# Modulation summed on TensorE, sixteen resident tiles of x, evictions on ScalarE, and a quarter of the values computed inside the attention

## Chip, cores and metric

The program runs on the 8 cores of one Trainium2 chip. Each core computes one batch element of 2048 rows by 1024 columns, and no core waits for another. The metric is the time in microseconds (us) of the slowest core.

## What is computed

```
mod = (silu(c) @ wmod).reshape(8, 6, 1, -1)          # wmod: 1024 x 6144
sa, ca, ga, sb, cb, gb = mod[:, 0] ... mod[:, 5]
ga, gb = sign(g) * max(|g|, 0.25)                    # both gates
h = layernorm(x) * (1 + ca) + sa
x = x + ga * attention(layernorm(h) * gamma + beta)  # 16 heads of 64, softmax, Wo
h = layernorm(x) * (1 + cb) + sb
x = x + gb * ternary_linear(int8_rounded(h))         # 1024 x 1024
```

The projections q, k and v, the scores, and the product with Wo run in bf16. wmod, c and x are float32.

## The kernel before, in words

Everything is one hand-written program: five instruction streams (TensorE, VectorE, ScalarE, GpSimd, SyncE), each executed in order, with semaphores between them. SyncE issues the plain DMAs and the DMA transposes on one queue (q1 in the profile), GpSimd issues the DMAs that cast float32 to bf16 on another (q0).

**First stage.** SyncE loads the first 2048 columns of wmod (the parts sa and ca) in eight chunks of 128 rows into three buffers `wst`. VectorE scales each chunk by silu(c), one number per partition, and adds it into `acc` (lines 459 to 467). TensorE then multiplies `acc` by a matrix of ones in float32 (line 740), which sums over the partitions and repeats the result in all of them. ScalarE writes `ca1` = 1 + ca, VectorE copies `sa`.

A loop over groups of two row tiles follows. On VectorE it does `bn_stats` (L474) and `bn_aggr`, the step x = (x - mean) * ca1 (L496), and the step x = x * rstd + sa (L512), which also gives the row sums. ScalarE squares the tile with a row sum (L378), takes the roots, and writes the second layer norm's result `yr` in bf16 (L370) into three buffers. SyncE transposes each `yr` tile into `x2T` (L218). Buffers `xt` hold 8 tiles of x; the load of tile i + 8 is issued behind the transpose of tile i (L221). After every fourth tile VectorE applies gamma and beta to 512 columns of `x2T` in place (L530) and signals `s_x2`. On that signal TensorE computes k and q of heads 0 and 1 for these 512 rows (L761; q for the first two blocks only) and the values of four row tiles in two halves of 512 columns, `value_unit` (L750; 32 units of 8 matmuls in all). VectorE copies k and q out of PSUM and squares them (L540 to L548), ScalarE copies the values. A matmul with ones (L774) sums the squares and VectorE takes the maxima (L519, L522), from which the guard of the exponent is formed. The last four value units lie behind the first two score blocks.

**Attention.** 64 steps h, each with 8 score blocks: a pair of score matmuls on the two halves of the array (L798, L799), one exponential of 128x1024 on ScalarE (L410), two matmuls with the values into bank 6 (L808). Each step also has `fill(h)`, 8 matmuls (L826) into bank 7 that project q or k of a later head pair, the sum of their squares (L836), and on VectorE the output `head_out` (L571, L572), the maximum, the eviction, half a reciprocal (L578) and sometimes the product L583. Four more parts of the modulation are summed on VectorE by `mod_sum`, one chunk in each of the steps 8 to 39 (L590, L594). They are spread over the partitions by a float32 matmul into bank 7 (`spread`, L848) in the steps of the table `SPREAD`, and the gate arithmetic follows on VectorE (L599 to L603). The ternary weights are decoded in steps 42 to 49 (L675, L678).

**Last stage.** Per row tile: the product with Wo, the residual, the layer norm, the rounding, and the ternary product.

Of the kernel before, what the change touches and what calls it, by code (L numbers as in the profile page):

```python
# [5 lines left out]
F32 = mybir.dt.float32  # L6
# [6 lines left out]
D = 1024  # L13
# [11 lines left out]
def build_nc():  # L25
# [25 lines left out]
    xt = sb("xt", [128, 8, D], F32, 32)  # L51
# [4 lines left out]
    wst = sb("wst", [128, 3, 2 * D], F32, 88)  # L56
# [14 lines left out]
    acc = sb("acc", [128, 2 * D], F32, 160)  # L71
# [7 lines left out]
    sq = sb("sq", [128, 512], BF16, 206.5)  # L79
# [31 lines left out]
    bst = small("bst", [128, 2, 2, 6], F32)  # L111
    mv1 = small("mv1", [128, 2, 2, 2], F32)
    lv1 = small("lv1", [128, 2, 2], F32)
    r1 = small("r1", [128, 2, 2], F32)
# [23 lines left out]
    assert cur[0] <= 206.5 * KB, cur[0] / KB  # L138
# [9 lines left out]
    d_w = [sem(f"d_w{i}") for i in range(3)]  # L148
    d_x = [sem(f"d_x{i}") for i in range(8)]
# [12 lines left out]
    s_e, s_const, s_one, s_acc, s_mod = sem("e"), sem("const"), sem("one"), sem("acc"), sem("mod")  # L162
    s_ca, s_sa = sem("ca"), sem("sa")
# [29 lines left out]
    def norms_before(u):  # L193
# [4 lines left out]
    PART = {1: 5, 2: 2, 3: 4, 4: 3}  # L198

    SPREAD = {16: (1, 0, 0), 17: (2, 0, 1), 18: (3, 0, 2), 24: (4, 1, 0), 25: (5, 1, 1),  # L200
              32: (6, 0, 0), 33: (7, 0, 1), 40: (8, 1, 0), 41: (9, 1, 1)}

    with nc.Block() as blk:

        @blk.sync
        def _(sy):
            sy.dma_start(cT[:, :], c_h.rearrange("o (k p) -> p (o k)", p=128),
                         allow_slow_non_contiguous=True).then_inc(d_c, 16)
            for i in range(8):
# [70 lines left out]
        def _(g):  # L280
# [6 lines left out]
            def load_qk(p):  # L287
                for w, wh in enumerate((wq_h, wk_h)):
# [4 lines left out]
            g.wait_ge(d_x[0], 16)  # L293
# [6 lines left out]
            g.memset(vt0[:, :, :, 64:128], 1.0)  # L300
            g.wait_ge(s_acc, 8)
# [11 lines left out]
            g.wait_ge(s_vp, 32)  # L313
            g.dma_start(gbias[:, :], fb_h.partition_broadcast(128)).then_inc(d_fb, 16)
            for p in range(6):
                if p == 4:
# [3 lines left out]
                if 1 <= p < 5:  # L320
                    for kc in range(4):
                        mod_load(PART[p], kc, 8 * (p - 1) + kc)

                g.wait_ge(s_fp, 8 * p + 2)
                load_qk(p + 2)
                if 1 <= p < 5:
                    for kc in range(4, 8):
                        mod_load(PART[p], kc, 8 * (p - 1) + kc)

# [13 lines left out]
        def _(a):  # L343
# [4 lines left out]
            a.wait_ge(s_mod, 1)  # L348
            a.activation(ca1[:, :], bank2(2), AF.Identity, bias=onec[:, 0:1]).then_inc(s_ca, 1)
            for it in range(12):  # L350
                if it < 8:
                    g = it
                    a.wait_ge(s_v1, g + 1)
                    a.activation(lv1[:, g % 2, :], mv1[:, g % 2, :, 1], AF.Ln, bias=epsc[:, 0:1])
                    a.drain()
                    a.activation(r1[:, g % 2, :], lv1[:, g % 2, :], AF.Exp, scale=-0.5
                                 ).then_inc(s_r1, 1)
                if 1 <= it < 9:
                    g = it - 1
                    a.wait_ge(s_v2, g + 1)  # L360
                    a.activation(lv2[:, 2 * g:2 * g + 2], va2[:, 2 * g:2 * g + 2], AF.Ln,
                                 bias=epsc[:, 0:1])
                    a.drain()
                    a.activation(r2[:, 2 * g:2 * g + 2], lv2[:, 2 * g:2 * g + 2], AF.Exp,
                                 scale=-0.5).then_inc(s_r2, 1)
                    a.wait_ge(s_n2, g + 1)
                    for i in (2 * g, 2 * g + 1):
                        if i >= 3:
                            a.wait_ge(d_t[i % 3], 16 * (i // 3))
                        a.activation(yr[:, i % 3, :], xt[:, i % 8, :], AF.Identity,  # L370
                                     bias=nm2[:, i:i + 1], scale=r2[:, i:i + 1]).then_inc(s_y, 1)
# [590 lines left out]
```

## Time and profile before

| | |
|---|---|
| median of 3 runs | 879.36 us (878.16 to 880.79) |
| the profiled execution: its time | 878.58 us |
| its slowest core: span | 877.0 us (the cores: 869.5 to 877.0) |
| mean granted TensorE clock, by core | 0.955 to 0.962 |
| TensorE busy | 716.5 us (82%) |
| ScalarE busy | 667.3 us (76%) |
| VectorE busy | 611.4 us (70%) |
| HBM | 60.31 MB read, 8.39 MB written |

The span is read in three stretches. Up to about 164 us the first stage runs and no engine is busy throughout. From there to 729 us the attention runs, with TensorE and ScalarE both busy nearly all the time. The rest is the last stage. A share of busy time over the whole span says little, since the three stretches have different limits; the rows below are taken stretch by stretch.

### The profile page before, as it was taken

To read this page: it belongs to the slowest core of one execution; us is meant where nothing else is said; L and a number is where in the kernel's file an instruction comes from. 1 tells how busy PE (TensorE), PEld (TensorE's weight loads), DVE (VectorE), ACT (ScalarE), POOL (GpSimd) and SP (SyncE) were. 2 spreads that over 40 slices of the span, in tenths; PEclk is the share of its full clock that TensorE was granted. 3 is DMA by queue.
4 is the path that set the end of the run, shared out by engine and by line. 5 is a ranking of instruction groups with operands and counts; after the bars stand their busy time and mean duration, and the time that the engine had idled before them with its cause. 6 is when DMAs were issued, how large, how long until landed. Compare 5 with 4: busy or idle time off the path is not lost.

```text
span 877.0 us, 12077 instructions; the slowest of 8 cores (869.5 to 877.0 us)
## 1 busy us (share of the span) xinstructions
PE 716.5 (82%) x3366; PEld 247.5 (28%) x3432; DVE 611.4 (70%) x911; ACT 667.3 (76%) x815; POOL 86.9 (10%) x86
## 2 busy tenths in 40 slices
PE   0204669999999989998989999999998777879877
PEld 0001224323222323322322322332332223334332
DVE  3599872246577788787767776787565656788885
ACT  0046464599999998999998999999999993555452
POOL 1220000010010010001011000000000001322331
PEclk9965789999999999999999999999999899989999
DMA  7997352040042234224235212212002241345434
GB/s 230 312 183 197 85 73 46 31 84 10 13 87 79 64 83 84 81 68 79 85 108 106 58 37 37 46 34 56 10 16 93 66 142 42 91 149 176 151 90 167
DMA packets 84096, 79.96 MB, mean 91 GB/s; under 512 B 63168, under 2 KB 71360, under 8 KB 83008
## 3 DMA queue, kind: packets, MB, share of 16 engines
q1 hardware_dynamic: 59024, 50.35, 20.9%
q0 software_dynamic: 25008, 28.85, 15.1%
q8 instruction: 29, 0.48, 0.2%
q14 instruction: 35, 0.29, 0.1%
HBM read 60.31 MB, written 8.39 MB: 78 GB/s over the span
## 4 chain that ended last, share of the span: by engine, by line
PE 59%; DVE 16%; issue 9%; ACT 9%; DMA 5%; DVEq 1%; ACTq 1%; SPq 0%; POOL 0%; POOLq 0%
PE PS L808 22%; PE PS L798 15%; PE PS L826 11%; PE PS L750 5%; ACT pr L410 5%; DMA wst<-wmod 4%; PE PS L836 2%; DVE x L697 2%; DVE hr L727 2%; DVE hr L730 2%; ACT jkb L425 2%; PE PS L924 2%; DVE bst L474 1%; DVE acc L466 1%; PE PS L740 1%
## 5 line engine op out<-in xcount | busy, mean ns | idle before, releaser
L410 ACT ACTIVATE pr<-PS,negB 128x1024 bf16<-128x1024 f32 x512 | 524.4, 1122 | 18.1 <-PE PS L799 17.2
L808 PE MATMUL PS<-pr,vt 128*128 128x512 bf16 x987 | 249.2, 384 | 6.0 <-issue 5.8
L808 PEld LDWEIGHTS PS<-pr,vt 128*128 128x128 bf16 x1024 | 85.9, 98 | 160.6 <-issue 86.2
L826 PE MATMUL PS<-x2T,wqk 128*128 128x512 bf16 x452 | 126.1, 379 | 4.4 <-issue 2.0
L571 DVE COPY ot<-PS 64x512 f32<-64x512 f32 x64 | 44.1, 689 | 103.2 <-PE PS L808 102.4
L578 DVE RECIPROCAL rt<-rt 128x256 f32<-128x256 f32 x64 | 111.6, 1745 | 0.3
L798 PE MATMUL PS<-q_st,k_st 64*128 64x512 bf16 x256 | 76.5, 379 | 17.7 <-ACT pr L410 16.2
L798 PE MATMUL PS<-q_sw,k_sw 64*128 64x512 bf16 x256 | 78.0, 385 | 8.4 <-ACT pr L410 8.3
L799 PE MATMUL PS<-q_st,k_st 64*128 64x512 bf16 x256 | 78.3, 386 | 0.0
L799 PE MATMUL PS<-q_sw,k_sw 64*128 64x512 bf16 x256 | 77.1, 381 | 0.0
L924 PE MATMUL PS<-wtf,qT 128*128 128x512 bf16 x251 | 61.0, 397 | 17.1 <-DVE x L704 16.9
L750 PE MATMUL PS<-wv,x2T 128*128 128x512 bf16 x252 | 61.3, 403 | 14.6 <-ACT vt L387 14.2
L908 PE MATMUL PS<-wop,attn 128*128 128x512 bf16 x251 | 58.9, 386 | 8.8 <-DVE x L697 8.5
L425 ACT ACTIVATE jkb<-x 128x1024 bf16<-128x1024 f32 x16 | 16.9, 1057 | 55.5 <-DVE x L697 55.5
L826 PEld LDWEIGHTS PS<-x2T,wqk 128*128 128x128 bf16 x464 | 40.1, 97 | 62.0 <-issue 27.9
L339 POOL TENSOR_TENSOR x<-x,gbias 128x1024 f32<-128x1024 f32 x16 | 37.7, 2354 | 122.0 <-DVE hr L730 122.0
L309 POOL DMA_DIRECT2D wst<-wmod x32 | 17.8, 557 | 278.2 <-DVE macc L594 195.9
L572 DVE COPY rt<-PS 64x512 f32<-64x512 f32 x64 | 44.1, 689 | 0.9
L761 PE MATMUL PS<-x2T,wqk 128*128 128x512 bf16 x46 | 13.8, 455 | 33.6 <-DVE x2T L530 33.5
L924 PEld LDWEIGHTS PS<-wtf,qT 128*128 128x128 bf16 x256 | 25.2, 101 | 52.4 <-issue 26.9
L750 PEld LDWEIGHTS PS<-wv,x2T 128*128 128x128 bf16 x256 | 26.1, 103 | 48.9 <-issue 22.4
L740 PE MATMUL PS<-acc,onesf 128*128 128x512 f32 x8 | 5.8, 892 | 38.9 <-DVE acc L466 38.9
(117 smaller groups left out, 740.9 us busy)
## 6 DMA issues: line engine op xcount, KB each, us to landing
wst<-wmod POOLq DMA_DIRECT2D x32, 512.0 KB, 4.1
wst<-wmod SPq DMA_DIRECT2D x8, 1024.0 KB, 8.7
xt<-x SPq DMA_DIRECT2D x16, 512.0 KB, 8.5
xr<-x SPq DMA_DIRECT2D x16, 512.0 KB, 3.3
out<-x SPq DMA_DIRECT2D x16, 512.0 KB, 3.2
q_sw<-q_st SPq DMA_DIRECT2D x64, 64.0 KB, 2.0
wos<-wo POOLq DMA_DIRECT2D x8, 512.0 KB, 4.7
wqk<-wq POOLq DMA_DIRECT2D x8, 256.0 KB, 6.4
```

Of the source, the lines that this page charges most:

```text
L339: g.tensor_tensor(x1[:, k % 7, :], x1[:, k % 7, :], gbias[:, :], ALU.add).then_inc(s_xg, 1)
L410: a.activation(pr[:, s % 7, :], bank2(2 * (s % 3)), AF.Exp, bias=negB[:, 4 * (p % 2) + qb:4 * (p % 2) + qb + 1], scale=0.125).then_inc(s_e ...
L571: v.tensor_copy(ot[val, o, :], PS[val, 6, :])
L572: v.tensor_copy(rt[val, o, :], PS[den, 6, :]).then_inc(s_o, 1)
L578: v.reciprocal(rt[:, n % 2, c], rt[:, n % 2, c])
L750: ins = t.matmul(PS[:, bank, :], x2T[:, k, i * 128:(i + 1) * 128], wvh[:, k, :], start=(k == 0), stop=(k == FC - 1))
L798: t.matmul(PS[:, b, :], ke, qe, start=True, stop=True)
L799: t.matmul(PS[:, b + 1, :], ko, qo, start=True, stop=True, tile_position=(64, 0)).then_inc(s_qk, 1)
L808: ins = t.matmul(PS[:, 6, :], vt[:, j + 8 * h, p % 4, m], pr[:, s % 7, c], start=(j == 0 and h == 0), stop=(j == 7 and h == 1))
L826: ins = t.matmul(PS[:, 7, :], wqk[:, up % 2, w, k, :], x2T[:, k, ub * 512:(ub + 1) * 512], start=(k == 0), stop=(k == 7))
L908: ins = t.matmul(PS[:, 2 * (k % 2) + c, :], attn[:, d, k * 128:(k + 1) * 128], wop[:, d, c * 512:(c + 1) * 512], start=(d == 0), stop=(d = ...
L924: ins = t.matmul(PS[:, 4 + 2 * (i % 2) + c, :], qT[:, i % 4, f, :], wtf[:, f, c * 512:(c + 1) * 512], start=(f == 0), stop=(f == FC - 1))
```

## The change

1. `acc` and its VectorE sum go. VectorE writes `scb`, eight 128x128 matrices that hold silu(c) of a chunk repeated in all columns. wmod is loaded in sixteen chunks of 128x1024 into four buffers, first the eight of ca and then the eight of sa. TensorE multiplies each chunk by its `scb` matrix in float32, two matmuls of 512 columns a chunk, accumulating in PSUM. ScalarE writes both `ca1` and `sa`.
2. Every tile of x has a buffer of its own. Tiles 0 to 3 are loaded before wmod. Tiles 4 to 15 are issued right behind the last chunk of wmod, and no load stands between the transposes. GpSimd issues Wq, Wk and the first half of Wv after the sixth chunk was multiplied, and the second half after the fourteenth.
3. The VectorE loop runs two groups ahead with its statistics and its first step (functions `stats` and `scale`). The k and q evictions and squares move to ScalarE. `gain` (gamma and beta) comes one step earlier, and the last block is split in two.
4. Of the value units, 24 stay in the first stage. The second half of the columns of tiles 8 to 15 is computed in steps 0 to 15 of the attention by `values`: 8 matmuls of 256 columns a step into bank 7, copied out by VectorE.
5. `mod_sum` moves from steps 8 to 39 to steps 18 to 43 and 48 to 55; `SPREAD` moves from steps 16 to 41 to steps 32 to 57.

The diff, cut to its core:

```diff
-    xt = sb("xt", [128, 8, D], F32, 32)
+    xt = [sb(f"xt{i}", [128, D], F32, 88 + 4 * i if i < 6 else 32 + 4 * (i - 6) if i < 14 else
+             (132, 148)[i - 14]) for i in range(NT)]
-    PART = {1: 5, 2: 2, 3: 4, 4: 3}
-    SPREAD = {16: (1, 0, 0), 17: (2, 0, 1), 18: (3, 0, 2), 24: (4, 1, 0), 25: (5, 1, 1),
-              32: (6, 0, 0), 33: (7, 0, 1), 40: (8, 1, 0), 41: (9, 1, 1)}
+    PART = ((5, 18, 0), (2, 26, 1), (4, 36, 0), (3, 48, 0))
+    SPREAD = {32: (1, 0, 0), 33: (2, 0, 1), 34: (3, 0, 2), 35: (4, 1, 0), 36: (5, 1, 1),
+              44: (6, 0, 0), 45: (7, 0, 1), 56: (8, 0, 0), 57: (9, 0, 1)}
 # SyncE
+            for i in range(4):
+                load_x(i)
+            for n in range(16):
+                if n >= 4:
+                    sy.wait_ge(s_acc, n - 3)
+                c = slice(D, 2 * D) if n < 8 else slice(0, D)
+                sy.dma_start(wst[n % 4][:, :], wm_h[n % 8 * 128:(n % 8 + 1) * 128, c]
+                             ).then_inc(d_w[n % 4], 16)
+            for i in range(4, NT):
+                load_x(i)
             for i in range(NT):
                 sy.wait_ge(s_y, i + 1)
                 sy.dma_start_transpose(x2T[:, :, i * 128:(i + 1) * 128], yr[:, i % 3, :]
                                        ).then_inc(d_t[i % 3], 16)
-                if i < 8:
-                    sy.dma_start(xt[:, i, :], x_h[(i + 8) * 128:(i + 9) * 128, :]
-                                 ).then_inc(d_x[i], 16)
 # GpSimd
+            g.wait_ge(s_acc, 6)
             load_qk(0)
             g.dma_start(wv[:, :, :], wv_h[:, 0:512].rearrange("(k r) c -> r k c", r=128)
                         ).then_inc(d_v[0], 16)
+            g.wait_ge(s_acc, 14)
             g.dma_start(wv2[:, :, :], wv_h[:, 512:1024].rearrange("(k r) c -> r k c", r=128)
                         ).then_inc(d_v[1], 16)
 # ScalarE
+                if it >= 3 and it % 2 == 1:
+                    ...
+                        a.wait_ge(s_kqp, n + j + 1)
+                        a.activation(st[:, 0, c], PS[:, j, :], AF.Copy).then_inc(s_kqe, 1)
+                        if b > 0:
+                            a.wait_ge(s_np, n)
+                        a.activation(sqp[:, j, :], PS[:, j, :], AF.Square).then_inc(s_sqr, 1)
 # VectorE
+            stats(0)
+            stats(1)
+            v.wait_ge(s_ca, 1)
+            scale(0)
+            scale(1)
+            v.wait_ge(d_gb, 32)
+            v.wait_ge(s_sa, 1)
+            for it in range(10):
                 if it < 8:
+                    v.wait_ge(s_r1, it + 1)
...
+                if it + 2 < 8:
+                    stats(it + 2)
...
+                if it + 2 < 8:
+                    scale(it + 2)
...
+                if it in (2, 4, 6):
+                    b = (it - 2) // 2
+                    gain(b, slice(b * 512, b * 512 + 512), True)
+                if it == 7:
+                    gain(3, slice(1536, 1792), False)
+                if it == 8:
+                    gain(3, slice(1792, 2048), True)
 # TensorE
+            for n in range(16):
+                t.wait_ge(d_w[n % 4], 16 * (n // 4 + 1))
+                for c in range(2):
+                    ins = t.matmul(PS[:, 2 * (n // 8) + c, :], scb[:, n % 8, :],
+                                   wst[n % 4][:, c * 512:(c + 1) * 512],
+                                   start=(n % 8 == 0), stop=(n % 8 == 7))
+                ins.then_inc(s_acc, 1)
...
+            def values(h, ks):
+                if h >= 16:
+                    return
+                i, c = 8 + h % 8, slice(256 * (h // 8), 256 * (h // 8) + 256)
+                for k in ks:
+                    if k == 0:
+                        t.wait_ge(s_fe, h + 1)
+                    ins = t.matmul(PS[:, 7, 0:256], x2T[:, k, i * 128:(i + 1) * 128], wv2[:, k, c],
+                                   start=(k == 0), stop=(k == 7))
+                if ks[-1] == 7:
+                    ins.then_inc(s_vp, 1)
...
                     for s in range(8 * h, 8 * h + 3):
                         pv(s)
+                    values(h, range(0, 4))
                 else:
+                    values(h, range(4, 8))
                     spread(h)
                     for s in range(8 * h + 3, 8 * h + 6):
                         pv(s)
```

In the program, SyncE's queue around the last chunk of wmod (`wst`), the loads of x (`xt`) and the first transposes reads like this before:

```order
L212 DMA wst_53<-wmod 128x2048 x8
L215 DMA xt_48<-x 128x1024 x8
L218 DMA_TRANSPOSE x2T_43<-yr_73 128x8x128
L221 DMA xt_48<-x 128x1024
L218 DMA_TRANSPOSE x2T_43<-yr_73 128x8x128
L221 DMA xt_48<-x 128x1024
```

and at the same place now, with one buffer name for each tile:

```order
L220 DMA wst2_85<-wmod 128x1024
L220 DMA wst3_86<-wmod 128x1024
L212 DMA xt4_56<-x 128x1024
L212 DMA xt5_57<-x 128x1024
...
L212 DMA xt14_66<-x 128x1024
L212 DMA xt15_67<-x 128x1024
L226 DMA_TRANSPOSE x2T_43<-yr_91 128x8x128 x16
```

Twelve loads of x now stand ahead of the first transpose where eight stood, and the other eight no longer alternate with the transposes.

On TensorE, step 0 of the attention from the second group of `fill` matmuls (`wqk`) on reads like this before (`pr` is the exponentials, `vt` the values, L798 and L799 the scores):

```order
L826 MATMUL PS<-x2T,wqk 128x512 x5
L798 MATMUL PS<-q_st,k_st 128x512
L799 MATMUL PS<-q_sw,k_sw 128x512
L798 MATMUL PS<-q_st,k_st 128x512
L799 MATMUL PS<-q_sw,k_sw 128x512
L808 MATMUL PS<-pr,vt_49 128x512 x6
L798 MATMUL PS<-q_sw,k_sw 128x512
L799 MATMUL PS<-q_st,k_st 128x512
L798 MATMUL PS<-q_sw,k_sw 128x512
L799 MATMUL PS<-q_st,k_st 128x512
L808 MATMUL PS<-pr,vt_49 128x512 x6
```

and now:

```order
L856 MATMUL PS<-x2T,wqk 128x512 x5
L826 MATMUL PS<-q_st,k_st 128x512
L827 MATMUL PS<-q_sw,k_sw 128x512
L826 MATMUL PS<-q_st,k_st 128x512
L827 MATMUL PS<-q_sw,k_sw 128x512
L836 MATMUL PS<-pr,vt_48 128x512 x6
L877 MATMUL PS<-wv_97,x2T 128x256 x4
L826 MATMUL PS<-q_sw,k_sw 128x512
L827 MATMUL PS<-q_st,k_st 128x512
L826 MATMUL PS<-q_sw,k_sw 128x512
L827 MATMUL PS<-q_st,k_st 128x512
L877 MATMUL PS<-wv_97,x2T 128x256 x4
```

Two groups of four matmuls of 256 columns (L877) were put into the step, one behind the first value products and one behind the next scores.

## Rows read from the trace of the kernel before

**Rows 1.** The page: the span, and the costliest group of instructions.

```profile
span 877.0 us, 12077 instructions; the slowest of 8 cores (869.5 to 877.0 us)
...
L410 ACT ACTIVATE pr<-PS,negB 128x1024 bf16<-128x1024 f32 x512 | 524.4, 1122 | 18.1 <-PE PS L799 17.2
```

**Rows 2.** Chain that ended last: start us, us, what.

```profile
38.94 5.83 PE PS L740 x8
...
44.86 1.16 DVE sa L480
...
171.88 1.12 ACT pr L410
```

**Rows 3.** Timeline of VectorE: start us, us, engine, line, operation.

```profile
59.12 2.47 DVE L474 BATCH_NORM_STATS2 bst<-xt 128x6 f32<-128x512 f32 x4
...
67.28 2.47 DVE L474 BATCH_NORM_STATS2 bst<-xt 128x6 f32<-128x512 f32 x4
...
75.44 2.67 DVE L530 TENSOR_SCALAR x2T<-x2T,gcol,bcol 128x512 bf16<-128x512 bf16 x8
```

**Rows 4.** Timeline of TensorE in the first stage.

```profile
78.25 6.55 PE L761 MATMUL PS<-x2T,wqk 128*128 128x512 bf16 x16 [33.50 <-DVE x2T L530]
84.64 7.07 PE L750 MATMUL PS<-wv,x2T 128*128 128x512 bf16 x31
...
99.49 9.62 PE L750 MATMUL PS<-wv,x2T 128*128 128x512 bf16 x32 [7.35 <-ACT vt L387]
```

**Rows 5.** Timeline of TensorE's weight loads, the sum over partitions.

```profile
42.48 0.34 PEld L740 LDWEIGHTS PS<-acc,onesf 128*128 128x128 f32 x1 [0.52 <-issue]
43.31 0.19 PEld L740 LDWEIGHTS PS<-acc,onesf 128*128 128x128 f32 x1 [0.49 <-issue]
43.74 0.19 PEld L740 LDWEIGHTS PS<-acc,onesf 128*128 128x128 f32 x1 [0.24 <-issue]
```

**Rows 6.** Stretches: us, busy by engine, clock, DMA share, GB/s.

```profile
0.00:10.00 10.00, 0.00 (x0) 0.00 (x0) 2.17 (x10) 1.49 (x2) 2.70 (x7) 1.00 0.70 150
20.00:30.00 10.00, 0.00 (x0) 0.00 (x0) 6.97 (x4) 0.00 (x0) 0.00 (x0) 1.00 0.99 290
30.00:40.00 10.00, 1.06 (x2) 0.57 (x3) 6.47 (x6) 0.00 (x0) 1.91 (x3) 1.00 0.98 323
```

**Rows 7.** DMA queues from 45 to 46 us: packets, MB, share.

```profile
q1 hardware_dynamic: 85, 0.30, 81.6%
q0 software_dynamic: 142, 0.04, 35.8%
```

**Rows 8.** DMA queues from 50 to 56 us.

```profile
q0 software_dynamic: 978, 0.93, 110.4%
```

**Rows 9.** SyncE's line 218, the transposes: from issue to landing.

```profile
DMA to landing us min/median/max: 3.1/3.6/7.2
```

**Rows 10.** Timeline of ScalarE in the first stage: two `yr`, one square.

```profile
65.04 2.37 ACT L370 ACTIVATE yr<-xt,nm,r 128x1024 bf16<-128x1024 f32 x2 [1.93 <-DVE nm L502]
67.32 1.04 ACT L378 ACTIVATE jka<-xt 128x1024 bf16<-128x1024 f32 x1
```

**Rows 11.** Timeline of TensorE, scores that begin two successive steps.

```profile
221.44 0.39 PE L799 MATMUL PS<-q_sw,k_sw 64*128 64x512 bf16 x1
...
229.61 0.39 PE L799 MATMUL PS<-q_st,k_st 64*128 64x512 bf16 x1
```

**Rows 12.** Timeline of ScalarE in the attention.

```profile
211.79 21.60 ACT L410 ACTIVATE pr<-PS,negB 128x1024 bf16<-128x1024 f32 x21
233.29 0.28 ACT L395 ACTIVATE gln<-gpr,epsc 128x1 f32<-128x1 f32 x1
```

**Rows 13.** Timeline of VectorE, outputs of steps 0, 16 and 17.

```profile
178.84 0.68 DVE L571 COPY ot<-PS 64x512 f32<-64x512 f32 x1 [4.59 <-PE PS L808]
...
315.80 0.68 DVE L571 COPY ot<-PS 64x512 f32<-64x512 f32 x1 [0.21 <-issue]
...
326.61 0.69 DVE L571 COPY ot<-PS 64x512 f32<-64x512 f32 x1 [0.21 <-issue]
```

More of the change, by code:

```diff
@@ L70, in build_nc @@
     pr = sb("pr", [128, 7, 1024], BF16, 160)
-    acc = sb("acc", [128, 2 * D], F32, 160)
+    scb = sb("scb", [128, FC, 128], F32, 160)
+    wst = [sb(f"wst{i}", [128, D], F32, (136, 140, 152, 156)[i]) for i in range(4)]
     ot = sb("ot", [128, 2, 512], F32, 174)
@@ L147, in build_nc @@
     d_c, d_gb, d_ws, d_fb = sem("d_c"), sem("d_gb"), sem("d_ws"), sem("d_fb")
-    d_w = [sem(f"d_w{i}") for i in range(3)]
-    d_x = [sem(f"d_x{i}") for i in range(8)]
+    d_w = [sem(f"d_w{i}") for i in range(4)]
+    d_x = [sem(f"d_x{i}") for i in range(NT)]
     d_t = [sem(f"d_t{i}") for i in range(3)]
@@ L311, in mod_load @@
                             ).then_inc(d_m[n % 2], 16)
[L313 to L316, printed above, removed]
+            for h in range(58):
+                if h == 32:
+                    g.wait_ge(s_vl, 20)
+                    g.dma_start(gbias[:, :], fb_h.partition_broadcast(128)).then_inc(d_fb, 16)
+                if h == 34:
                     g.wait_ge(s_pv, 256)
@@ L319, in _ @@
                         g.dma_start(pk[:, b, :], pk_h[b * 128:(b + 1) * 128, :]).then_inc(d_pk, 16)
[L320 to L328, printed above, removed]
+                if h + 2 in PARTW:
+                    n, kc, _ = PARTW[h + 2]
+                    mod_load(PART[n][0], kc, 8 * n + kc)
+                if h % 8 == 3 and h < 48:
+                    g.wait_ge(s_fp, h - 1)
+                    load_qk(h // 8 + 2)
             g.wait_ge(s_fe, 58)
@@ L391, in guard_root @@
+                if it in (3, 4, 5, 6):
+                    for n in range(4 * (it - 3), 4 * (it - 3) + 4):
+                        value_out(n)
+                if it == 7:
+                    for n in range(16, 20):
+                        value_out(n)
             def guard_root(e):
@@ new lines, in gain @@
+            def gain(b, c, last):
+                for i in range(c.start // 128, c.stop // 128):
+                    v.wait_ge(d_t[i % 3], 16 * (i // 3 + 1))
+                for k in range(FC):
+                    ins = v.tensor_scalar(x2T[:, k, c], x2T[:, k, c], gcol[:, k:k + 1],
+                                          bcol[:, k:k + 1], ALU.mult, ALU.add)
+                if last:
+                    ins.then_inc(s_x2, 1)
+            stats(0)
+            stats(1)
+            v.wait_ge(s_ca, 1)
@@ L745, in _, with value_unit @@
             t.wait_ge(d_qk[0], 32)
-            def value_unit(n, bank):
-                i, wvh = 4 * (n // 8) + n % 4, (wv, wv2)[n // 4 % 2]
+            def value_unit(i, half, bank):
+                wvh = (wv, wv2)[half]
                 for k in range(FC):
@@ L763, in _ @@
                     ins.then_inc(s_kqp, 1)
-                for n in range(8 * b, 8 * b + 4):
-                    if n == 0:
-                        t.wait_ge(d_v[0], 16)
-                    if n >= 4:
-                        t.wait_ge(s_ve, n - 3)
-                    value_unit(n, 2 + n % 4)
+                if b == 0:
+                    t.wait_ge(d_v[0], 16)
+                if b < 3:
+                    for i in range(4):
+                        if b > 0:
+                            t.wait_ge(s_ve, 8 * b - 3 + i)
+                        value_unit(4 * b + i, 0, 2 + i)
+                else:
+                    t.wait_ge(s_ve, 20)
+                    value_unit(12, 0, 4)
                 if b > 0:
@@ L854, in spread @@
                 ins.then_inc(s_mp, 1)
-            t.wait_ge(s_kqe, 6)
-            t.wait_ge(s_ve, 28)
+            value_unit(13, 0, 5)
+            t.wait_ge(s_sqr, 6)
             qk(0)
             qk(1)
+            value_unit(14, 0, 7)
+            t.wait_ge(s_vl, 2)
+            qk(2)
             t.wait_ge(s_nm, 6)
-            for n in range(28, 32):
-                value_unit(n, 4 + n % 4)
-            t.wait_ge(s_vl, 2)
+            value_unit(15, 0, 6)
             for m in range(NS // 2):
```

278 lines of the change are left out of this document (117 added, 161 removed).

## The prediction

> **What bounds the kernel now.** I read the page first, then the chain that ended last, then the timeline of each engine in the first stage and over a few steps of the attention. The page gives a span of 877.0 us for an execution of 878.58 us, so 1.6 us lie outside, and 512 exponentials of 524.4 us in all [rows 1], 1.02 us each when they run back to back.
>
> In the first stage the chain runs through the loads of wmod, the float32 matmuls at 38.94 and the copy of sa that ends at 46.0 [rows 2]. From there VectorE is never idle: it takes 67.28 - 59.12 = 8.16 us for two row tiles, until gamma and beta of the first block end at 75.44 + 2.67 = 78.1 [rows 3]. TensorE starts then. It needs 6.55 us for 16 matmuls, 0.41 each, after 33.5 us of idleness, and 0.22 each once it has worked for a while [rows 4]. Its first value units after the next idle stretch are slow again: 9.62 us for 32. From there it waits for x2T or for evictions, with value units in between, until the fourth exponential starts at 171.88 [rows 2]. From that one on the exponentials run without long gaps, so it is my mark for the end of the stage.
>
> In the attention two engines are full. A step of TensorE takes 229.61 - 221.44 = 8.17 us [rows 11], and 21 exponentials take 21.60 us, 8.2 for a step, with 0.8 us more where a root of the guard stands between them [rows 12]. The 16 steps between the outputs at 178.84 and 315.80 took 136.96 us, 8.56 each [rows 13]. Whatever TensorE gets in addition there is paid, except where it now waits for a guard.
>
 The granted clock in that stretch reads 1.00 throughout [rows 6], so here I trust the spacing. A chunk is four passes, 3.3 us slow and 1.7 fast; 16 chunks take 27.5 us fast plus about 2.2 for a slow start.
>
> The loads decide more. 1.50 MB moved in the first 10 us, then 0.290 MB a us at a DMA share of 0.99 [rows 6]. Four tiles of x and all of wmod's chunks are 2.10 + 8.39 = 10.49 MB: 10 + 8.99 / 0.290 = 41.0 us. Alone, TensorE would end at 13.8 (first chunk landed) + 27.5 + 2.2 = 43.5. But GpSimd's casting loads now start behind the sixth chunk, at about 30 us. In the one stretch where both queues are full, q1 has 81.6 of 117.4 points of share, 70% [rows 7]. The 11.0 us of q1's work left at 30 become 15.7, the last chunk lands at 45.7, and with 1.7 for its matmuls and 1.2 for the copy sa stands at 48.6. Bounds: 44.7 (TensorE alone), and 55.6 (Wq, Wk and Wv's half, 1.57 MB at the 0.155 MB a us that q0 moves by itself [rows 8], all ahead of wmod, and slow last passes). Before it was 46.0.
>
> **2. Statistics ahead.** Two groups have their statistics and first step done by then, hidden under wmod's loads; without that cover each would cost some 5 us on VectorE. The period stays 8.16 us, since each turn has the same instructions. The first x2T would be ready at 48.6 + 3 * 8.16 + 2.67 = 75.8, 2.3 us earlier than now.
>
> **3. What is late next: the transposes.** SyncE issues tiles 4 to 15 in one go, and the transposes follow on the same queue. Twelve tiles are 6.29 MB, 19.5 us at 0.323 MB a us [rows 6], 27.8 at 70%: they last until 73.5, and the first transpose (0.26 MB, 0.9 us) lands at 74.4. `yr` has three buffers, so ScalarE can't write tile 3 before the first transpose landed. It would start it at 48.6 + 2 * 8.16 + 1.2 = 66.1 [rows 10]. Behind it in ScalarE's queue are two squares (1.04 us and a short read each), and VectorE waits for those before its next first step. There is about 0.5 us of slack. So 74.4 - 66.1 - 0.5 = 7.8 us are lost and the first x2T comes at 83.5. Bounds: 75.8 when the loads end before 66, and 87.4 when q1 waits for all of q0's 2.62 MB (16.9 us). Now a transpose takes 3.6 us, 7.2 at the worst [rows 9], and the loads of x alternate with them.
>
> The Trainium skill, "DMA: Bandwidth & Descriptors", section on queues, rings and completion order, says that a DMA engine takes its queues in turn, a packet at a time, and each ring in order. With equal turns by time (an estimate by that page) sa would stand near 55 and x2T near 87, which gives 879 in place of the 875 below; rows 7 show 70 to 30, and I go by the row.
>
> **4. From the first x2T to the fourth exponential.** Now 171.88 - 78.1 = 93.8 us. After, block by block. Block 0: 6.55 for k and q, 6.9 for four value units, 0.4 for the norms, 1.3 for the maxima (VectorE now waits for them in the same turn), 8.16 for the next turn, 2.67 for gamma and beta: 26.1, with the other half of the values beside it. Block 1: 5.9 + 6.9 + 0.7, 1.3, a turn without statistics and first step of 4.9, 2.67: 22.2. Block 2: its `yr` tiles are done 8.2 us in, the last transpose 3.6 later, half of gamma and beta 1.4: 13.3. Block 3: k in 3.3 (slow clock after idleness), value unit and norm 2.8, maximum and guard 2.3 beside a value unit, then exponentials and the last value units, with one gap: 12.7. Sum 74.3, so 19.5 us less, give or take 4. Eight value units of 1.73 us left the stage and the turns overlap TensorE better. Moving the evictions to ScalarE costs nothing here, since it has idle time in every turn.
>
> The fourth exponential starts at 83.5 + 74.3 = 157.8, that is 14.1 us earlier.
>
> **5. Values in the attention.** Eight matmuls of 256 columns a step, which the trace doesn't have. Half of 0.216 (7.07 us for 31 to 32 [rows 4]) is 0.108, the whole of it 0.216. I take 0.108, as the time goes with the columns, and 0.1 for the groups: 8.17 + 0.86 + 0.1 = 9.13 us a step. Over 16 steps that is 9.1 us more than 136.96, with the first step 10.1. The guard's time is absorbed by that. Bounds: 0 (if ScalarE sets TensorE's pace) and +24. VectorE's copy comes when it is idle, and bank 7 is free then.
>
> **6. Modulation steps moved.** Step 17 took 326.61 - 315.80 = 10.81 us with VectorE busy throughout [rows 13], since mod_sum, gate and normalisation met. Seven steps had a spread and a mod_sum, now three; but four now have a mod_sum and a decoding. I set 0, give or take 3.
>
> **Sum.** -14.1 + 10.1 + 0 = -4.0: 878.58 becomes 874.6, and since the median of the runs is 0.8 above the profiled one, 875.
>
> **Rivals.** (a) The transposes are not held up, because q1 gets nearly all of the DMA or the loads of x end before 66 us: x2T at 75.8, -21.8 + 10.1, 868. For it: q1 kept 0.30 of 0.34 MB in rows 7. Against it: the byte count leaves only few us even at full rate. 0.24. (b) Slower: the 256-column matmuls cost nearly as much as full ones, each waiting for its own weights. At 0.216 the step is 10.0 us, +24, and the time 889; it decides from 0.139 us a matmul on, where the whole gain is gone. For it: TensorE has no slack to hide a weight load; against it, weight loads lie beside matmuls now. 0.16. (c) The added matmuls are free, because TensorE only follows ScalarE at 8.2 us: 865. For it: the two numbers are equal; against it, no wait shows in that step. 0.08. The forecast itself has 0.52, with a range of its own from 871 to 880.
>
> **From these to numbers.** A difference under 0.3% (876.7 to 882.0) is about what can't be told from no change. The forecast's case puts 0.30 below and 0.19 within, 0.03 above; (a) and (c) are faster; of (b) 0.02 falls within. Faster 0.62, same 0.21, slower 0.17. The range from 866 to 883 leaves out the far ends of (b) and (c).
>
> **What would show it.** The last chunk's matmuls end near 47.5, the first transpose lands near 74 and ScalarE has a gap of some 8 us before the fourth `yr`. The first x2T is ready near 83, the fourth exponential starts near 158, steps 1 to 15 take 9.1 us each, TensorE without gaps. Wrong I would be if the first x2T came at 76, or if TensorE still waited for ScalarE in these steps.

## The result, and the profile after

The changed kernel takes 889.23 us (median; 887.97 to 889.53), the kernel before in the same session 880.08. The ratio is 1.0104, with an interval from 1.0089 to 1.0119: 9 us slower, where I had forecast 875. Throughout, the medians leave out executions in which cores of a die ran longer at a lower clock; the ratios of e9_wv2_later and e11_wv2_later_values_back still hold a few of them.

The page, with the group that answers to [rows 1], and the group of the new sum:

```profile
span 887.4 us, 12429 instructions; the slowest of 8 cores (881.0 to 887.4 us)
...
L438 ACT ACTIVATE pr<-PS,negB 128x1024 bf16<-128x1024 f32 x512 | 528.5, 1123 | 18.0 <-PE PS L827 16.5
...
L762 PE MATMUL PS<-wst,scb 128*128 128x512 f32 x64 | 31.8, 631 | 28.2 <-DMA wst<-wmod 28.1
```

The exponentials are as long as before. What is new is that TensorE waits 28.1 us for wmod, in ten pieces, 18.95 of them before the first chunk. Its timeline (start us, us, count, and in brackets the idle time before and what ended it):

```profile
18.95 12.31 PE L762 MATMUL PS<-wst,scb 128*128 128x512 f32 x24 [18.95 <-DMA wst<-wmod]
31.95 1.96 PE L762 MATMUL PS<-wst,scb 128*128 128x512 f32 x4 [0.68 <-DMA wst<-wmod]
...
58.09 1.95 PE L762 MATMUL PS<-wst,scb 128*128 128x512 f32 x4 [1.25 <-DMA wst<-wmod]
97.13 5.24 PE L785 MATMUL PS<-x2T,wqk 128*128 128x512 bf16 x16 [37.08 <-DVE x2T L511]
```

Two stretches show why (columns as in [rows 6]), with the queues of the second (40 to 45 us: packets, MB, share):

```profile
20.00:25.00 5.00, 5.00 (x11) 2.28 (x10) 0.00 (x0) 0.00 (x0) 0.00 (x0) 1.00 0.51 171
...
40.00:45.00 5.00, 3.36 (x8) 1.06 (x6) 2.85 (x3) 0.00 (x0) 0.00 (x0) 1.00 1.23 305
```

```profile
q1 hardware_dynamic: 344, 1.26, 73.2%
q0 software_dynamic: 902, 0.26, 49.5%
```

From 20 to 25 us TensorE is full and the DMA half empty: a load waits for the chunk four ahead of it, and TensorE began late. Its first chunk was also slow, with weight loads 0.85 us apart, and 0.43 apart from 22.23 on:

```profile
20.79 0.34 PEld L762 LDWEIGHTS PS<-wst,scb 128*128 128x128 f32 x1 [0.52 <-issue]
21.64 0.34 PEld L762 LDWEIGHTS PS<-wst,scb 128*128 128x128 f32 x1 [0.52 <-issue]
22.23 0.19 PEld L762 LDWEIGHTS PS<-wst,scb 128*128 128x128 f32 x1 [0.25 <-issue]
22.66 0.19 PEld L762 LDWEIGHTS PS<-wst,scb 128*128 128x128 f32 x1 [0.24 <-issue]
```

From 40 us on the reverse holds; the casts' queue takes its share, and TensorE starves between chunks. The sixteen loads of wmod take, from issue to landing:

```profile
DMA to landing us min/median/max: 3.9/9.3/16.3
```

With the 1.96 us of a chunk's matmuls that is a round trip of 11.3 us for four buffers, or 2.8 us a chunk. From 31.95 to 58.09 nine chunks went by, 2.9 us each, where the matmuls alone need 1.7.

ScalarE: the copy of `sa`, then the third and the fourth `yr`. VectorE: the first step that waits for `sa`, the wait in the same turn as the fourth `yr`, and gamma and beta of the first block.

```profile
60.15 1.02 ACT L379 ACTIVATE sa<-PS 128x1024 f32<-128x1024 f32 x1 [22.34 <-PE PS L762]
...
77.43 1.24 ACT L410 ACTIVATE yr<-xt,nm,r 128x1024 bf16<-128x1024 f32 x1 [1.75 <-DVE nm L545]
88.06 1.24 ACT L410 ACTIVATE yr<-xt,nm,r 128x1024 bf16<-128x1024 f32 x1 [9.39 <-DMA x2T<-yr]
```

```profile
61.41 1.28 DVE L528 SCALAR_TENSOR_TENSOR xt<-xt,r,sa 128x1024 f32<-128x1024 f32 x1 [18.56 <-ACT sa L379]
...
91.49 0.16 DVE L536 SCALAR_TENSOR_TENSOR mm<-sh 128x2 f32<-128x2 f32 x1 [9.00 <-ACT jka L386]
...
94.31 2.67 DVE L511 TENSOR_SCALAR x2T<-x2T,gcol,bcol 128x512 bf16<-128x512 bf16 x8
```

`sa` is ready at 61.2 where it was at 46.0 [rows 2], the first x2T at 97.0 where it was at 78.1 [rows 3]. The fourth exponential starts at 173.53 (171.88 in [rows 2]), and the outputs of steps 0, 16 and 63 come at

```profile
182.98 0.68 DVE L582 COPY ot<-PS 64x512 f32<-64x512 f32 x1 [2.38 <-PE PS L836]
...
327.65 0.68 DVE L582 COPY ot<-PS 64x512 f32<-64x512 f32 x1 [2.19 <-PE PS L836]
...
738.29 0.70 DVE L582 COPY ot<-PS 64x512 f32<-64x512 f32 x1 [2.75 <-PE PS L836]
```

The span's 10.4 us divide up by these marks. The stage is 1.65 later. From the fourth exponential to the first output is 9.45 where it was 6.96, so 2.5. The 16 steps take 144.67 where 136.96 stood [rows 13], so 7.7. From there to the last output it is 2.2 less, behind it 0.7 more. So the stage won 17.2 us between x2T and the fourth exponential, and had lost 18.9 ahead of it.

### The profile page after: what moved, and what is told of

It reads as the page before. It is cut to its first block, busy times and chain, and to the rows that moved or that the text cites. A ratio compares the mean times of both kernels' runs of the same rounds, so it can differ in the third digit from the quotient of the medians.

```text
span 887.4 us, 12429 instructions; the slowest of 8 cores (881.0 to 887.4 us)
## 1 busy us (share of the span) xinstructions
PE 747.6 (84%) x3552; PEld 262.4 (30%) x3552; DVE 597.8 (67%) x914; ACT 673.7 (76%) x820; POOL 88.3 (10%) x86
## 4 chain that ended last, share of the span: by engine, by line
PE 62%; DVE 13%; ACT 8%; DMA 7%; issue 7%; DVEq 1%; ACTq 1%; SPq 0%
PE PS L836 23%; PE PS L826 15%; PE PS L856 11%; DMA wst<-wmod 5%; ACT pr L438 4%; PE PS L774 3%; PE PS L866 2%; DVE hr L746 2%; DVE hr L749 2%; DMA x2T<-yr 2%; DVE x L716 2%; ACT jkb L453 2%; PE PS L785 2%; PE PS L877 2%; PE PS L762 2%
## 5 line engine op out<-in xcount | busy, mean ns | idle before, releaser
L836 PE MATMUL PS<-pr,vt 128*128 128x512 bf16 x1024 | 255.1, 382 | 0.3 <-DVE nq L637 0.2
L856 PE MATMUL PS<-x2T,wqk 128*128 128x512 bf16 x464 | 128.8, 380 | 0.6 <-DVE vt L625 0.6
L785 PE MATMUL PS<-x2T,wqk 128*128 128x512 bf16 x48 | 18.6, 568 | 50.1 <-DVE x2T L511 50.1
L762 PE MATMUL PS<-wst,scb 128*128 128x512 f32 x64 | 31.8, 631 | 28.2 <-DMA wst<-wmod 28.1
L774 PE MATMUL PS<-wv,x2T 128*128 128x512 bf16 x192 | 43.5, 382 | 0.0
L954 PEld LDWEIGHTS PS<-wop,attn 128*128 128x128 bf16 x256 | 25.0, 99 | 41.5 <-issue 13.2
```

The costliest lines, as they stand in the source:

```text
L762: ins = t.matmul(PS[:, 2 * (n // 8) + c, :], scb[:, n % 8, :], wst[n % 4][:, c * 512:(c + 1) * 512], start=(n % 8 == 0), stop=(n % 8 == 7))
L774: ins = t.matmul(PS[:, bank, :], x2T[:, k, i * 128:(i + 1) * 128], wvh[:, k, :], start=(k == 0), stop=(k == FC - 1))
L836: ins = t.matmul(PS[:, 6, :], vt[:, j + 8 * h, p % 4, m], pr[:, s % 7, c], start=(j == 0 and h == 0), stop=(j == 7 and h == 1))
L856: ins = t.matmul(PS[:, 7, :], wqk[:, up % 2, w, k, :], x2T[:, k, ub * 512:(ub + 1) * 512], start=(k == 0), stop=(k == 7))
L954: ins = t.matmul(PS[:, 2 * (k % 2) + c, :], attn[:, d, k * 128:(k + 1) * 128], wop[:, d, c * 512:(c + 1) * 512], start=(d == 0), stop=(d = ...
```

## Experiments

### What makes sa late

Two theories: the casts on the other queue take the share, or four buffers let the loads run dry while TensorE is slow. The first run (e1_casts_late) holds the casts back:

```diff
-            g.wait_ge(s_acc, 6)
+            g.wait_ge(s_acc, 16)
...
-            g.wait_ge(s_acc, 14)
+            g.wait_ge(s_acc, 16)
```

> Edit: GpSimd issues all of its casting loads (Wq, Wk, both halves of Wv) only after the sixteenth chunk of wmod was multiplied. Theory A (the casts take turns with wmod on the DMA engines, 40 to 50% of the share from 35 us on): without them the 3.7 MB of q1 that were left at 35 us take 13 us, sa is ready near 51 in place of 61.2. The loads of x then meet the casts, the bytes in all are the same, so the first transpose still lands near 88, the fourth yr still waits, and the fourth exponential moves by under 3 us: 886 to 889. Rival B (wmod is limited by its four buffers and TensorE's slow start, not by the casts): sa stays at 58 to 61, the time at 889 or up to 3 more, since the casts come later. Rival C (fixed number of bytes ahead of everything): sa earlier, the rest unmoved, 889.

890.33 us, ratio 1.0115 (1.0097 to 1.0133). `sa` comes at 56.4, 4.8 earlier than in the changed kernel (by the median of the eight cores 53.5 in place of 60.7, so 7.3), and nothing of it arrives at the end. The fourth `yr` still waits, by 5.85 us. Its `sa`, and the pass of gamma and beta with VectorE's wait ahead of it:

```profile
55.38 1.02 ACT L379 ACTIVATE sa<-PS 128x1024 f32<-128x1024 f32 x1 [16.37 <-PE PS L762]
```

```profile
94.31 5.96 DVE L511 TENSOR_SCALAR x2T<-x2T,gcol,bcol 128x512 bf16<-128x512 bf16 x8 [8.22 <-DMA x2T<-yr]
```

The casts now run from 60 to 95 us, beside the loads of x and the transposes, and the pass starts at 94.31 as before. The bytes were only moved, and the pass takes 5.96 us in place of 2.67, which the next section explains.

The second run (e4_twelve_buffers) gives wmod twelve buffers; the eight new ones lie where x2T is written later:

```diff
-    wst = [... (136, 140, 152, 156)[i]) for i in range(4)]
+    wst = [... (136, 140, 152, 156, 0, 4, 8, 12, 16, 20, 24, 28)[i]) for i in range(12)]
...
-                if n >= 4:
-                    sy.wait_ge(s_acc, n - 3)
+                if n >= 12:
+                    sy.wait_ge(s_acc, n - 11)
```

> Edit: wmod has twelve buffers of 512 KB in place of four (eight of them in the space of x2T, which is empty then), so no load waits for TensorE before the thirteenth. Rival B (the queue runs dry at 20 to 25 us, DMA share 0.51, because TensorE starts at half speed and gives its buffers back late): sa comes 5 to 8 us earlier, at 53 to 56. Theory A (sharing with the casts from 35 us on costs most): 1.0 MB more is moved by 35 us, 3 to 4 us, and sa comes at 57 to 58; in both cases the fourth yr still waits and the time is within 3 us of 889, most likely 887.

882.93 us, ratio 1.004 (1.0024 to 1.0056): 6.3 us less than the changed kernel.

```profile
18.20 26.57 PE L762 MATMUL PS<-wst,scb 128*128 128x512 f32 x56 [18.20 <-DMA wst<-wmod]
45.65 3.67 PE L762 MATMUL PS<-wst,scb 128*128 128x512 f32 x8 [0.88 <-DMA wst<-wmod]
```

```profile
20.00:25.00 5.00, 5.00 (x10) 2.21 (x9) 0.00 (x0) 0.00 (x0) 0.00 (x0) 1.00 0.97 288
```

With the casts where they were, TensorE runs nearly through, the DMA stays full from 20 us on, and `sa` is ready at 50.4, 10.8 earlier (by the median of the cores 50.0, so 10.7). The buffers were the main cause. The two theories are not two separate costs, though. These are the queues from 40 to 45 us, as above for the changed kernel:

```profile
q1 hardware_dynamic: 377, 1.37, 87.6%
q0 software_dynamic: 379, 0.10, 20.9%
```

With twelve loads in line q1 moved as many packets as the casts' queue and kept 87.6%; with four it had moved 344 packets to 902 and kept 73.2%. So part of what the casts took, they took because q1 had nothing ready. Both repairs in one kernel, without any other change, were not tried.

A third run (e6_ca_x_sa) put the loads of x0 to x3 between the halves of wmod (on top of the three repairs below), so that TensorE starts sooner:

```diff
-            for i in range(4):
-                load_x(i)
             for n in range(16):
+                if n == 8:
+                    for i in range(4):
+                        load_x(i)
```

> Edit: as with the three repairs, and tiles 0 to 3 of x are loaded between the ca half and the sa half of wmod in place of ahead of both. Theory A (TensorE's 16 chunks are what sa waits for, and it can't start before the first has landed at 18 to 19 us): TensorE starts near 9, sa is ready at 43 to 45, the time 864 to 869. Rival B (the bytes decide): sa early, but the first transposes late, the first x2T not more than 2 us earlier than with the three repairs alone.

876.03 us, ratio 0.9964 (0.9953 to 0.9975); the kernel it starts from has 0.997. TensorE starts at 10.15 but idles 8 us for the second half, the granted clock is then at half, and `sa` comes at 57.6:

```profile
39.56 16.91 PE L766 MATMUL PS<-wst,scb 128*128 128x512 f32 x32 [8.03 <-DMA wst<-wmod]
```

```profile
40.00:45.00 5.00, 5.00 (x7) 1.74 (x7) 4.65 (x4) 0.18 (x1) 0.00 (x0) 0.50 1.07 294
```

### What holds the transposes

In e2_x_behind the loads of tiles 10 to 15 are put behind the transposes:

```diff
-            for i in range(4, NT):
+            for i in range(4, 10):
                 load_x(i)
...
                 sy.dma_start_transpose(...)
+                if i + 10 < NT:
+                    load_x(i + 10)
```

> Edit: only tiles 4 to 9 of x are issued behind wmod, tile i + 10 behind transpose i as the kernel before did with i + 8. Theory A (the transposes stand in SyncE's queue behind twelve loads of x): sa stays at 61.2, the fourth yr no longer waits 9.4 us, the first x2T is ready near 61.2 + 27.2 = 88.4 in place of 96.9, and the time falls by 8 us to 881. Rival B (the transposes are late because the DMA engines are full, whatever the order): the first transpose lands at 84 to 88 again, the time falls by under 3 us.

886.57 us, ratio 1.008 (1.0063 to 1.0097). Though `sa` was later here (64.8), no `yr` waits, and x2T would be ready as soon as VectorE can take it:

```profile
89.06 2.37 ACT L412 ACTIVATE yr<-xt,nm,r 128x1024 bf16<-128x1024 f32 x2 [1.80 <-DVE nm L547]
```

```profile
89.32 5.95 DVE L513 TENSOR_SCALAR x2T<-x2T,gcol,bcol 128x512 bf16<-128x512 bf16 x8 [0.40 <-DMA x2T<-yr]
```

The mechanism of the prediction's step 3 is confirmed. But the pass itself takes 5.95 instead of 2.67, here and in e1_casts_late (5.96), e3_both (5.32) and e4_twelve_buffers (5.94). In those runs GpSimd clears a value tile at the same time; in e4_twelve_buffers, where the pass starts at 85.01:

```profile
85.88 3.64 POOL L308 MEMSET vt<- 128x4096 bf16 x1 [39.69 <-ACT yr L410]
```

In the same execution the clearing came only behind the pass on two cores (on core 5 at 87.81, the pass at 85.08), and there the pass took 2.67. In the changed kernel it began at 97.04, just behind the pass.

> Edit: both of the above, the casts after wmod and the loads of x behind the transposes. Theory A (two separate costs): sa near 51, first x2T at 78 to 83 (the casts now slow the transposes, 7 us in the kernel before), the fourth exponential at 155 to 160, the time 871 to 877. Rival B (buffers, not casts): sa at 58 to 61 and the time 880 to 882, as with the loads of x alone. Rival C (bytes decide): no more than 2 us better than the better one of the two single edits.

Casts held back and x behind the transposes, in one kernel: only two executions, 883.28 and 883.56, which is 3.2 below e2_x_behind (886.57); no ratio. Theory A's 871 to 877 is missed: the fourth `yr` waits 5.28, for now the casts lie beside the transposes.

Then the three repairs together, twelve buffers, x behind the transposes, and the clearing held until the pass is done:

```diff
             g.wait_ge(s_y, 6)
+            g.wait_ge(s_x2, 1)
             g.memset(vt1[:, :, :, 64:128], 1.0).then_inc(s_one, 1)
```

> Edit: twelve buffers for wmod, x behind the transposes from tile 10 on, and GpSimd's memset of vt1 behind the first x2T (in three of the four runs before it lay on top of gamma and beta, which took 5.3 to 6.0 us in place of 2.7). Theory A (queue depth for wmod, order of x behind it, the memset: three separate costs): sa near 50, first x2T at 78 to 81, the fourth exponential at 154 to 158, the time 870 to 874. Rival B (the bytes decide once the queue is full: 17 MB and the casts take until about 80 in any order, and the transposes with them): first x2T at 82 to 85, the time 875 to 879.

876.57 us, ratio 0.997 (0.9959 to 0.998), faster than the kernel before.

```profile
74.93 1.24 ACT L413 ACTIVATE yr<-xt,nm,r 128x1024 bf16<-128x1024 f32 x1 [4.07 <-DMA x2T<-yr]
```

```profile
83.35 2.67 DVE L514 TENSOR_SCALAR x2T<-x2T,gcol,bcol 128x512 bf16<-128x512 bf16 x8 [2.08 <-DMA x2T<-yr]
```

The pass is at 2.67 again; a transpose is still waited for. The time is that of rival B (the bytes decide); e12_wv2_behind_pass below, with the same bytes, shows that their order was the limit. The queues from 55 to 65 us:

```profile
q0 software_dynamic: 1568, 1.43, 102.8%
q1 hardware_dynamic: 239, 0.22, 18.4%
```

> Two of the three repairs of e5_three_repairs: twelve buffers for the modulation's weights, and the clearing of the value tile moved off the pass over the transposed x; all x tiles are loaded ahead of the transposes, as in the changed kernel. Against e4_twelve_buffers it isolates the clearing: theory, that pass takes 2.67 us instead of 5.94 and the fourth exponential moves 3.3 us earlier, from 167.59 to 164.3, the time from 882.9 to 879.6. Rival (the pass is not what the keys wait for, so nothing moves): 882.9. Against e5_three_repairs it isolates the order of the loads: the fourth normalized tile waits 8 to 9 us here and 4.07 there, so e5_three_repairs should be 3 to 4 us ahead.

The same without the move of x: seven executions, median 879.89. The pass takes 2.67 on all eight cores. The three runs are of three sessions, so each is set beside the kernel before of its own: 1.3 us above it here, 3.5 above in e4_twelve_buffers, 3.0 below in e5_three_repairs. Holding the clearing back has won 2.3 (3.3 expected), and the order of the loads is worth 4.3 (3 to 4 expected).

Then the second half of Wv later, after the fourth normalized tile:

```diff
-            g.wait_ge(s_acc, 14)
+            g.wait_ge(s_y, 4)
             g.dma_start(wv2[:, :, :], ...)
```

> The kernel of e5_three_repairs, with the one change that the copies of the second half of Wv are issued after the fourth normalized tile of the stream's scale, and so not while the transposes of x are due. Theory (in e5_three_repairs, from 55 to 65 us, the casts' queue takes 99 to 106% of the engines and the transposes' queue 9 to 28%: the transposes are starved by that copy): the fourth normalized tile waits under 2 us for its transpose (4.07 there), the pass over the transposed x starts near 79 to 81 us (83.35 there), the fourth exponential is at 156 to 158 (160.67), the time 872 to 874. Rival (the bytes are the same, and the copy only lands later and delays the value products in its turn, or the transposes are held by something else): fourth exponential at 160 to 162, time 876 to 878.

Median of eight executions 877.65 (876.48 to 878.88), ratio 1.0016 (0.9985 to 1.0048): nothing gained. The `yr` tiles no longer wait, but the pass starts at the same time as in e5_three_repairs:

```profile
75.75 2.37 ACT L413 ACTIVATE yr<-xt,nm,r 128x1024 bf16<-128x1024 f32 x2 [1.80 <-DVE nm L548]
```

```profile
83.31 2.67 DVE L514 TENSOR_SCALAR x2T<-x2T,gcol,bcol 128x512 bf16<-128x512 bf16 x8 [7.71 <-DMA x2T<-yr]
```

GpSimd issued the copy at 70.68, so it lay on the last transposes of the block instead of the first. From 75 to 83 us the queues stood at

```profile
q0 software_dynamic: 1020, 1.03, 81.4%
q1 hardware_dynamic: 1109, 0.46, 36.3%
```

and those transposes took 7.4 us to land. The Trainium skill, "DMA: Bandwidth & Descriptors", section on queues, rings and completion order, has each DMA engine take its queues in turn by the packet. The rows agree where both queues have work: 1020 packets to 1109 here, 377 to 379 in e4_twelve_buffers. A packet of the casts holds 1.0 KB here and one of the transposes' queue 0.4, so equal turns leave that queue 36.3 of the share to 81.4.

The last run drew the consequence: that copy only after the pass. Its base is e11_wv2_later_values_back, below.

```diff
-            g.wait_ge(s_y, 4)
+            g.wait_ge(s_x2, 1)
             g.dma_start(wv2[:, :, :], ...)
```

> The kernel of e11_wv2_later_values_back, with the copies of the second half of Wv issued only after the first pass over the transposed x. In e9_wv2_later and e11_wv2_later_values_back they were issued at 70 us, still beside the last transposes of block 0, and the pass started at 83.3 to 84.6, about 5 us after the last normalized tile (78.1). Theory (the copy on the other queue stretches the last transposes): the pass starts at 80 to 82 us, 3 us earlier than with the copy beside them, the second half of the values does not wait for the copy (its products are due at 98, the copy lands 12 us after its issue), and the time is 873 to 874 where the undisturbed executions of e11_wv2_later_values_back are at 875.6. Rival (the transposes share the engines with the loads of x between them on their own queue, whatever the other queue does): the pass at 83 to 84, the time 875 to 877.

870.1 us (868.69 to 870.64), the kernel before 879.51 beside it, ratio 0.9888 (0.9872 to 0.9904). It is the best version, 9 us ahead of the kernel before and 19 ahead of the changed kernel (889.23, in another session). All 32 value products are in its first stage, so part 4 of the change is not in it.

```profile
73.78 2.37 ACT L413 ACTIVATE yr<-xt,nm,r 128x1024 bf16<-128x1024 f32 x2 [1.80 <-DVE nm L548]
```

```profile
77.09 2.67 DVE L514 TENSOR_SCALAR x2T<-x2T,gcol,bcol 128x512 bf16<-128x512 bf16 x8 [3.46 <-DMA x2T<-yr]
```

The pass waits 3.46 where 7.71 stood in e9_wv2_later. Against its own base the gain is larger. This is the pass on core 4, first in e11_wv2_later_values_back, then here:

```profile
81.86 2.67 DVE L514 TENSOR_SCALAR x2T<-x2T,gcol,bcol 128x512 bf16<-128x512 bf16 x8 [7.97 <-DMA x2T<-yr]
...
76.40 2.67 DVE L514 TENSOR_SCALAR x2T<-x2T,gcol,bcol 128x512 bf16<-128x512 bf16 x8 [2.03 <-DMA x2T<-yr]
```

On cores 4 to 7 `sa` comes at the same time in both (49.2 to 50.1, and 49.2 to 50.3), and the pass waits 1.5 to 2.9 us in place of 8.0 to 8.7. So the copy cost some 6 us there, twice the 3 that were forecast, and the medians are 5.5 apart (875.6 and 870.1, in two sessions).

### Values and modulation

All 32 value products back in the first stage (e7_values_back), with the changed kernel otherwise as it is:

```diff
-                if h < 16:
-                    v.wait_ge(s_vp, 25 + h)
-                    ...
-                    values(h, range(0, 4))
-                    values(h, range(4, 8))
...
+                    for n in range(8 * b + 4, 8 * b + 8):
+                        t.wait_ge(s_ve, n - 3)
+                        value_unit(4 * b + n % 4, 1, 2 + n % 4)
```

> Edit: the changed kernel with all 32 value units in the first stage and none in the attention, as in the kernel before. Theory A (a step of the attention costs TensorE 8.17 us without and 9.04 with them): steps 1 to 15 at 8.56 on average, 7.7 us less over 16 steps, and 1 to 2 less in the first; the fourth exponential comes 9 to 14 us later than 173.5. The sum is -10 + 9 to 14: the time 888 to 893. Rival B (the gaps of 5 us in TensorE's first stage absorb the eight units): the fourth exponential under 4 us later, the time 881 to 884.

888.61 us, ratio 1.010 (1.0078 to 1.0122), beside 1.0104 of the changed kernel.

```profile
190.14 0.68 DVE L582 COPY ot<-PS 64x512 f32<-64x512 f32 x1 [4.24 <-PE PS L824]
...
325.57 0.68 DVE L582 COPY ot<-PS 64x512 f32<-64x512 f32 x1 [2.19 <-PE PS L824]
...
739.44 0.70 DVE L582 COPY ot<-PS 64x512 f32<-64x512 f32 x1 [2.83 <-PE PS L824]
```

The first output is 7.2 later, the 16 steps 9.2 shorter (135.43), the steps behind 3.2 longer, the rest 1.0 shorter: what leaves the stage, the attention pays for. From the fourth exponential to the first output it is 7.96 here and 9.45 in the changed kernel. Why the later steps grow was not tried.

> The kernel of e9_wv2_later, with all 32 value products back in the first stage as in the kernel before. Theory (values in the attention neither gain nor lose, from e7_values_back, 888.61 against 889.23 of the changed kernel): within 1.5 us of e9_wv2_later, the fourth exponential 7 to 8 us later and the first 16 steps 7 to 9 us shorter. Rival (with the stage's front short, ScalarE's or TensorE's load in it binds sooner, and the value products there cost their full time): 3 us or more slower than e9_wv2_later, with the first 16 steps still 7 to 9 us shorter.

The same on top of e9_wv2_later: five executions have a median of 875.6 (874.99 to 876.89), so 2.0 less than its 877.65; the interval of the ratio, 0.9988 to 1.0068, doesn't settle such a difference. The rival, 3 us slower, is out. Where the front is short, leaving the values in the stage is no worse.

The tables of the modulation steps as before (e8_modulation_back; `SPREAD` likewise, cut here):

```diff
-    PART = ((5, 18, 0), (2, 26, 1), (4, 36, 0), (3, 48, 0))
+    PART = ((5, 8, 0), (2, 16, 1), (4, 24, 0), (3, 32, 1))
...
```

> Edit: the changed kernel with mod_sum in steps 8 to 39 and the spreads in steps 16 to 41, as in the kernel before. Theory A (the moved steps gain 2.2 us: 16 to 31 took 138.1 in place of 144.5, 32 to 47 took 144.1 in place of 139.5): the time 2 us longer, 891. Rival B (mod_sum in steps 8 to 15 is hidden now, since TensorE needs 9.04 us there and VectorE waits): still 891, as hidden work costs nothing in either. Rival C (the loads of wmod for it disturb the first steps): 893 or more.

889.6 us, ratio 1.0118 (1.0098 to 1.0138). Step 0 to step 63 takes 555.8 us here and 555.3 in the changed kernel: no cost and no gain of the move can be told.

## Why the prediction was wrong

**Step 1 failed.** `sa` stood at 61.2, not at 48.6, and beyond the upper bound of 55.6. I let the first chunk land at 13.8 and then let the loads run at the DMA's full rate, beside casts at 70% of it. TensorE began at 18.95. And the rate of a load that waits for its buffer is not that of the DMA: the share fell to 0.51 while TensorE worked through its first chunks, and each later chunk is a round trip, 2.9 us. With twelve buffers and nothing else changed, `sa` is at 50.4. So 10.8 of the 12.6 us go with the wait on `s_acc`, which I had read in the diff and never put into the sum. My bounds varied what others take from the queue, not whether the queue has work.

The 70% was read from one microsecond [rows 7]. In stretches of 5 us from 35 to 60 us q1 kept 51 to 61% of what the two queues took, and 79 to 81% with twelve buffers (40 to 55 us): the split was a result of the wait as well. Equal turns by time, my other estimate, are not what came either. The turns went by the packet, and q1's packets in e4_twelve_buffers were 3.6 KB, the casts' 0.26. That its 50.4 lies close to my 48.6 is in part luck: I had the loads as the limit, and there TensorE is, which runs nearly through from a start at 18.20.

**Step 2** was a little too dear: the turns take 7.92 us (61.41 to 77.25 is two), not 8.16.

**Step 3 held as a mechanism.** Loads of x ahead of the transposes held the fourth `yr`, by 9.39 us where 7.8 was forecast. In e4_twelve_buffers, with `sa` near the forecast, it is 8.83. The term counts from `sa`, so it did not swallow the delay: the late wmod made the loads of x late too. x2T was some 13.5 us late: 12.6 from `sa` and 1.3 more from VectorE's wait (9.14 by turns of 7.92, for 7.8), less 0.5 from the turns. Rival (a), no wait, did not come. That the Wv copy lies on the transposes was in the bounds only; it is worth some 6 us at the end (e11_wv2_later_values_back against e12_wv2_behind_pass).

**Step 4** was 2.3 us short: 76.6 from x2T to the fourth exponential, forecast 74.3. The pass of the last block covers it: the forecast counted one half, 1.4 us, as if the other were done ahead, but both halves ran back to back, in 4.18:

```profile
156.40 4.18 DVE L511 TENSOR_SCALAR x2T<-x2T,gcol,bcol 128x256 bf16<-128x256 bf16 x16
```

**Step 5 held**: 2.5 and 7.7 are 10.2 us, forecast 10.1. That they meet so closely is luck, as the parts were 1.0 and 9.1. Taking the value products alone out (e7_values_back) gives 1.5 and 9.2. Half-width matmuls do cost half: the step grew from 8.17 to 9.03, so 0.86 for eight, 0.108 each.

```profile
187.42 0.60 PE L877 MATMUL PS<-wv,x2T 128*128 128x256 bf16 x4
```

In this stretch ScalarE has a gap of 0.26 us twice a step: TensorE sets the pace. Rival (b) would have given steps of 10 us, (c) of 8.2; they take 9.03.

```profile
218.47 6.40 ACT L438 ACTIVATE pr<-PS,negB 128x1024 bf16<-128x1024 f32 x6 [0.26 <-PE PS L827]
225.12 2.12 ACT L438 ACTIVATE pr<-PS,negB 128x1024 bf16<-128x1024 f32 x2 [0.26 <-PE PS L827]
```

**Step 6** was 0, and is 0 by e8_modulation_back. The marks have -2.2 behind step 16, but that is not the move's: from the output of step 16 to that of step 63 it was 412.8 us before, is 410.6 now, and 409.6 in e8_modulation_back, which has the old tables. Its cause stays open.

The sum again with measured terms: the stage +1.65 in place of -14.1, steps 5 and 6 and what follows +8.7 in place of +10.1, together +10.4. The verdict hung on the stage. The slower side had in my chances, but for 0.03 of the forecast's own, only rival (b), a mechanism of TensorE; that a load's own wait for a buffer could undo the stage was no case of mine.

## What to carry to other kernels

Where a loop of loads waits for its consumer, work out the round trip (buffers times bytes, over the time from issue to landing plus the time that the consumer takes for one) beside the rate of the DMA, and take the slower; more buffers cost nothing while their space is idle. A queue that runs short of work also loses share to the other one. A queue that is emptied of loads ahead of a small urgent transfer must also be free of bulk on the other queue: list what each queue has under way at the moment when the first transfer that others wait for is issued. And a repair shows its worth only when the next thing in line is moved too: holding back the casts alone brought nothing, though `sa` came 4.8 us earlier, since they then lay on the transposes and the pass met the clearing.

## What the runs showed of the hardware

A GpSimd clearing of 3.5 us beside VectorE's bf16 pass stretches it from 2.67 us to 5.32 to 5.96 in four runs, at most by nearly its own length; moved away, or late by itself as on two cores of e4_twelve_buffers, it leaves the pass at 2.67. A float32 operation with two tensor inputs beside the same clearing kept its 1.28 us (in the changed kernel at 98.10, the clearing at 97.04). The Trainium skill, "SBUF — State Buffer", section on the two separate sides, describes a pair of ports that VectorE and GpSimd do not share out: whichever starts first holds it for the whole instruction. The added 3.3 us agree with that. A tiny operation at the start took 2.49 us while the first clearing ran (4.07 to 7.6). In the kernel before, where no clearing runs then, it took 0.17:

```profile
5.14 2.49 DVE L481 TENSOR_SCALAR ce<-ce 128x8 f32<-128x8 f32 x1 [3.55 <-ACT ce L352]
```

It costs nothing there, since wmod has not landed.
